# GRU solver head: block sums made already turned, weights in halves, and the first two normed tiles turned by a diagonal

## What was changed

The block sums are made directly in turned form (features on partitions): each x tile is the stationary operand, 128 of its columns at a stride of 4 at a time, and the selection matrix the moving one. The copy of the sums by ScalarE and their four transposes fall away. The two identity matmuls for y tiles 0 and 1 stand between the sums. Wk and Wo come in two DMAs each, and the products wait for halves. Tiles 0 and 1 of x1 are turned without being made first: x + beta is turned into the bank by a matmul with the identity, then (y - mean) * gamma is accumulated on it by a matmul with the diagonal of 1/std, which ScalarE builds. VectorE makes the untransposed x1 of these tiles later, behind tiles 2 and 3. Projection into the bank for tiles 2 and 3 now comes behind the turning of tiles 0 and 1. Of the warm matmuls only the first 14 and the 28 at the end stay.

```diff
-WARM = (14, 2, 3, 9, 11, 7, 28)
+WARM = (14, 28)
...
+        row_scales = add[:, SLOTS - 2:SLOTS, 0:P]
...
-        turn_banks = [p_z[3], p_rn[1], p_z[3], p_rn[2]]
+        turn_banks = [p_z[3], p_z[0], p_z[3], p_rn[2]]
...
-                sp.dma_start(wk_sb[:], wkT.rearrange("(p c) n -> p c n", c=C)).then_inc(wk_in, 16)
-                sp.dma_start(wo_sb[:], woT.rearrange("(p c) n -> p c n", c=C)).then_inc(wo_in, 16)
+                for half, landed in enumerate((wk_in, wk_rest_in)):
+                    rows = slice(half * C // 2, half * C // 2 + C // 2)
+                    sp.dma_start(wk_sb[:, rows, :], wkT.rearrange("(p c) n -> p c n", c=C)[:, rows, :]).then_inc(landed, 16)
+                for half, landed in enumerate((wo_in, wo_rest_in)):
+                    rows = slice(half * C // 2, half * C // 2 + C // 2)
+                    sp.dma_start(wo_sb[:, rows, :], woT.rearrange("(p c) n -> p c n", c=C)[:, rows, :]).then_inc(landed, 16)
...
-                act.wait_ge(rows_done, 1)
-                act.copy(block_rows[:], p_x[1][0:SUM_BLOCKS, :]).then_inc(rows_out, 1)
...
                 deviations(0)
+                act.wait_ge(rstd_ready, 1)
+                for n in range(N // SEGS):
+                    act.activation(row_scales[:, n, :], ident[:], ACT.Copy, scale=std[:, 1, n:n + 1]
+                                   ).then_inc(scales_ready, 1)
                 for n in range(N // SEGS):
                     x1_out(n)
                 deviations(2)
...
+                def centred(m):
+                    dve.scalar_tensor_tensor(out=y[:, m, :], in0=y_of(m), scalar=mv[:, m, 0:1], in1=gamma_b[:],
+                                             op0=ALU.subtract, op1=ALU.mult).then_inc(xg_ready, 1)
+
+                def scaled(m):
+                    dve.wait_ge(xg_ready, m + 1)
+                    dve.wait_ge(xb_ready, m + 1)
+                    dve.scalar_tensor_tensor(out=x1[:, m, :], in0=y[:, m, :], scalar=std[:, 1, m:m + 1],
+                                             in1=xb[:, m, :], op0=ALU.mult, op1=ALU.add).then_inc(x1_ready, 1)
+
                 moments(0)
-                normed(0)
+                dve.wait_ge(norm_in, 48)
+                dve.wait_ge(mv_ready, 2)
+                centred(0)
+                dve.wait_ge(std_ready, 1)
+                dve.reciprocal(std[:, 1, 0:2], std[:, 0, 0:2]).then_inc(rstd_ready, 1)
+                centred(1)
                 summed(2)
                 summed(3)
                 moments(2)
                 normed(2)
+                dve.wait_ge(rstd_ready, 1)
+                for m in range(N // SEGS):
+                    scaled(m)
...
                 pe.wait_ge(sel_made, 2 * N)
+                pe.wait_ge(id_made, 1)
                 for n in range(N):
                     pe.wait_ge(x_in[n], 16)
-                    last = pe.matmul(p_x[1][0:SUM_BLOCKS, :], sel[:, n, :], x_sb[:, n, :], start=(n == 0),
-                                     stop=(n == N - 1))
-                last.then_inc(rows_done, 1)
-                pe.wait_ge(id_made, 1)
-                pe.matmul(y_banks[0][:], ident[:], x_sb[:, 0, :], start=True, stop=False)
-                pe.wait_ge(rows_out, 1)
-                for c in range(C):
-                    last = pe.transpose(p_x[0][:, c * SUM_BLOCKS:c * SUM_BLOCKS + SUM_BLOCKS], block_rows[:, c:D:C],
-                                        ident[0:SUM_BLOCKS, 0:SUM_BLOCKS])
+                    for c in range(C):
+                        last = pe.matmul(p_x[0][:, c * SUM_BLOCKS:c * SUM_BLOCKS + SUM_BLOCKS], x_sb[:, n, c:D:C],
+                                         sel[:, n, :], start=(n == 0 and c == 0), stop=(n == N - 1),
+                                         skip_group_check=True)
+                    if n in (1, 2):
+                        pe.matmul(y_banks[n - 1][:], ident[:], x_sb[:, n - 1, :], start=True, stop=False)
                 last.then_inc(br_done, 1)
                 pe.wait_ge(norm_in, 32)
                 pe.matmul(p_z[0][:], ones_row[:], norm_rows[:, 0, :], start=True, stop=True).then_inc(beta_wide, 1)
-                pe.matmul(y_banks[1][:], ident[:], x_sb[:, 1, :], start=True, stop=False)
-                warm(WARM[1])
                 pe.wait_ge(br_ready, 1)
                 pe.wait_ge(wk_in, 16)
                 for c in range(C):
+                    if c == C // 2:
+                        pe.wait_ge(wk_rest_in, 16)
                     last = pe.matmul(p_x[1][0:SUM_BLOCKS, :], brT[:, c, :], wk_sb[:, c, :], start=(c == 0),
                                      stop=(c == C - 1))
                 last.then_inc(keys_done, 1)
...
                 for n in range(2):
                     pe.matmul(y_banks[n][:], exp_rows[:], values[:], start=False, stop=True).then_inc(proj_done, 1)
-                    warm(WARM[2 + n], p_z[0])
+                pe.wait_ge(xb_ready, N)
+                for n in range(N // SEGS):
+                    for c in range(C):
+                        pe.matmul(turn_banks[n][:, c * P:c * P + P], xb[:, n, c * P:c * P + P], ident[:], start=(c == 0),
+                                  stop=False, skip_group_check=True)
+
+                def turn_rows(n):
+
+                    pe.wait_ge(xg_ready, n + 1)
+                    pe.wait_ge(scales_ready, n + 1)
+                    for c in range(C):
+                        last = pe.matmul(turn_banks[n][:, c * P:c * P + P], y[:, n, c * P:c * P + P],
+                                         row_scales[:, n, :], start=False, stop=True, skip_group_check=True)
+                    last.then_inc(x1_turned, 1)
+
+                turn_rows(0)
+                turn_rows(1)
                 pe.wait_ge(key_sq, 1)
                 pe.wait_ge(key_dot, 1)
                 pe.matmul(p_x[1][:], exp_rows[:], values[:], start=True, stop=True).then_inc(proj_done, 1)
-                warm(WARM[4])
 
                 def turn_x1(n):
-                    pe.wait_ge(x1_ready, n + 1)
+                    pe.wait_ge(x1_ready, n - N // SEGS + 1)
                     if n == 2:
                         pe.wait_ge(x1T_ready, n - 1)
...
-                for n in range(N // SEGS):
-                    turn_x1(n)
-                    warm(WARM[5])
                 for i in range(TOTAL):
```

More of the change, by code:

```diff
@@ L115, in cond_resid_gru @@
         gi = sb("gi", [P, C, GATES, T])
-        block_rows = gi[0:SUM_BLOCKS, 0, 0, :]
         base16 = wih_sb[:, :, 0:2 * T].bitcast(F16).rearrange("p c (m g t) -> p m c g t", m=2, g=2)
@@ L163, in cond_resid_gru @@
         sum_bank = p_z[(TOTAL - 3) % Z_BANKS]
-        (wk_in, wo_in, wih_in, whh_in, rows_in, norm_in, bias_in, id_zero, id_made, consts, rows_blank, pads_blank, sel_made, q_made, beta_wide, gamma_wide, rows_done, rows_out, br_done,
+        (wk_in, wk_rest_in, wo_in, wo_rest_in, wih_in, whh_in, rows_in, norm_in, bias_in, id_zero, id_made, consts, rows_blank, pads_blank, sel_made, q_made, beta_wide, gamma_wide, br_done,
          br_ready, keys_done, key_sq, key_dot, key_rms, key_inv, score_made, score_wide, score_out, score_sb,
          top_made, low_made, exp_made, den_inv, exp_turned, exp_ready, values_done, values_out, proj_done, xb_ready, whh_diff_ready, steps_far, far_ready, far_within,
-         y_ready, stats_ready, mv_ready, std_ready, rstd_ready, xg_ready, x1_ready, x1_turned, x1T_ready, starts,
+         y_ready, stats_ready, mv_ready, std_ready, rstd_ready, xg_ready, scales_ready, x1_ready, x1_turned, x1T_ready, starts,
          brz_ready, whh16_ready, whh_low_ready, at_mid_ready, base_rn_done, base_z_done, bases_kept, rn_done, z_done, z_ready, seeded, grz_ready, r_ready, gi16_ready,
@@ L173, in cond_resid_gru @@
          r_moved, r_sq, r_still, r_h, r_sum, r_read, r_turned, r_out, r_stored) = [sem(n) for n in (
-            "wk_in wo_in wih_in whh_in rows_in norm_in bias_in id_zero id_made consts rows_blank pads_blank sel_made q_made beta_wide gamma_wide "
-            "rows_done rows_out br_done br_ready keys_done key_sq key_dot key_rms key_inv score_made score_wide "
+            "wk_in wk_rest_in wo_in wo_rest_in wih_in whh_in rows_in norm_in bias_in id_zero id_made consts rows_blank pads_blank sel_made q_made beta_wide gamma_wide "
+            "br_done br_ready keys_done key_sq key_dot key_rms key_inv score_made score_wide "
             "score_out score_sb top_made low_made exp_made den_inv exp_turned exp_ready values_done values_out "
             "proj_done xb_ready whh_diff_ready steps_far far_ready far_within y_ready stats_ready mv_ready "
-            "std_ready rstd_ready xg_ready x1_ready x1_turned x1T_ready starts brz_ready whh16_ready "
+            "std_ready rstd_ready xg_ready scales_ready x1_ready x1_turned x1T_ready starts brz_ready whh16_ready "
             "whh_low_ready at_mid_ready base_rn_done base_z_done bases_kept rn_done z_done z_ready seeded grz_ready r_ready gi16_ready "
@@ L765, in _ @@
                 for c in range(C):
+                    if c == C // 2:
```

(3 more changed lines are left out.)

## What the kernel has to compute

```python
block_repr = x.reshape(8, 64, D).sum(1)         # 8 blocks of 64 rows
keys = block_repr @ Wk.T
keys = keys / sqrt(mean(keys**2) + eps) * rms_weight
attn = softmax(keys @ q)                        # 8 scores
proj = (attn @ block_repr) @ Wo.T               # one row, added to all rows of x
y  = x + proj
x1 = x + (y - mean(y)) / sqrt(var(y) + eps) * gamma + beta
h[t] = GRU(x1[t], h[t-1])                       # gi = x1 @ W_ih + b_ih, gh = h @ W_hh + b_hh
out = x1 + h
```

## The kernel as it stood

| what | value |
|---|---|
| profiled execution, its own time | 232.01 us |
| its span, slowest core (all: 229.3 to 230.1) | 230.1 us |
| busy PE, VectorE (DVE), ScalarE (ACT), GpSimd (POOL) | 96%, 76%, 70%, 49% |
| chain that ended last: PE, DVE, ACT, POOL | 65%, 9%, 7%, 3% |
| granted TensorE clock, all 40 slices | 9 tenths or more |
| x tiles: four DMAs of 256 KB, issue to landing | 4.6 us (median) |
| Wk, then Wo: one DMA of 1024 KB each, issue to landing | 9.8 and 13.3 us |
| Wk and Wo issued at | 2.60 and 3.08 us |
| first matmul of x tile 0, 1 (DMA), started | 4.34 and about 5.34 us |

### Its profile

One profiled execution on the slowest core, in us unless ns is written; L12 is line 12 of the kernel. 1 busy time (PEld: TensorE's weight loads), 2 busy tenths in 40 slices (PEclk: granted clock), 3 DMA queues, 4 the chain that ended last, 5 costly groups with the idle time before them and its releaser, 6 DMA issues.

```text
span 230.1 us, 4979 instructions; the slowest of 8 cores (229.3 to 230.1 us)
## 1 busy us (share of the span) xinstructions
PE 219.9 (96%) x1656; PEld 178.9 (78%) x1656; DVE 174.2 (76%) x389; ACT 161.6 (70%) x479; POOL 113.0 (49%) x164
## 2 busy tenths in 40 slices
PE   7799999999999799999999999889999999999991
PEld 3223688888888688888888888768888888888781
DVE  3055894265768799999999686678788788888895
ACT  2006334557595888777876787988888988989992
POOL 2000002131332454445444377997778787788990
PEclk9999999999999999999999999999999999999999
DMA  5899960000000000000000000000000000000004
GB/s 140 273 314 341 343 244 0 0 3 0 1 0 0 3 0 3 3 1 3 0 3 0 3 0 3 3 0 3 0 1 4 0 3 0 3 3 0 3 0 182
DMA packets 3084, 10.84 MB, mean 47 GB/s; under 512 B 738, under 2 KB 738, under 8 KB 2804
## 3 DMA queue, kind: packets, MB, share of 16 engines
q1 hardware_dynamic: 2592, 10.49, 13.8%
q10 hardware_dynamic: 468, 0.05, 0.3%
HBM read 9.49 MB, written 1.05 MB: 46 GB/s over the span
## 4 chain that ended last, share of the span: by engine, by line
PE 65%; DVE 9%; ACT 7%; POOL 3%; issue 3%; ACTq 0%; DVEq 0%; POOLq 0%
PE p_rn L892 25%; PE p_z L892 12%; PE p_rn L860 5%; PE p_rn L879 3%; PE p_rn L881 3%; PE p_rn L850 3%; PE p_rn L852 3%; PE p_z L860 2%; DVE h_fin L670 2%; DVE h_cur L670 2%; PE p_z L852 1%; PE p_z L850 1%; PE p_z L872 1%; PE p_rn L872 1%; DVE h L682 1%
## 5 line engine op out<-in xcount | busy, mean ns | idle before, releaser
L331 POOL TENSOR_TENSOR add<-wo_sb,x_sb 128x256 f32<-128x256 f32 x88 | 63.9, 729 | 45.7 <-ACT x_sb L467 31.7
L892 PE MATMUL p_rn<-d,whh 128*128 128x256 f16 x320 | 55.1, 273 | 1.0 <-POOL d L341 0.6
L892 PE MATMUL p_rn<-h,whh 128*128 128x256 f16 x256 | 43.9, 273 | 0.2 <-DVE h L682 0.2
L892 PE MATMUL p_z<-d,whh 128*128 128x256 f16 x160 | 43.6, 272 | 0.0
L467 ACT ACTIVATE x_sb<-p_rn 128x256 f32<-128x256 f32 x88 | 33.8, 384 | 8.1 <-DVE p_rn L660 6.9
L432 ACT ACTIVATE wk_sb<-p_rn 128x256 f32<-128x256 f32 x76 | 29.3, 386 | 13.3 <-PE p_rn L892 10.8
L682 DVE TENSOR_TENSOR_SCAN h_cur<-p_z,h_cur,add 128x256 f32<-128x256 f32 x40 | 29.6, 747 | 10.1 <-POOL add L331 9.1
L892 PEld LDWEIGHTS p_rn<-d,whh 128*128 128x128 f16 x320 | 30.3, 98 | 6.9 <-POOL d L341 2.1
L660 DVE TENSOR_TENSOR p_rn<-p_rn,gi 128x256 f32<-128x256 f32 x80 | 34.1, 426 | 1.9
L892 PE MATMUL p_z<-h,whh 128*128 128x256 f16 x128 | 34.9, 272 | 0.0
L315 POOL CAST gi_sb<-gi 128x512 f16<-128x512 f32 x8 | 4.9, 613 | 59.1 <-DVE gi L623 59.1
(11 more groups left out here) (167 smaller groups left out, 384.7 us busy)
## 6 DMA issues: line engine op xcount, KB each, us to landing
wih_sb<-w_ih SPq DMA_DIRECT2D x4, 768.0 KB, 16.6
whh_sb<-w_hh SPq DMA_DIRECT2D x4, 768.0 KB, 22.4
x_sb<-x SPq DMA_DIRECT2D x4, 256.0 KB, 4.6
wk_sb<-wkT SPq DMA_DIRECT2D x1, 1024.0 KB, 9.8
wo_sb<-woT SPq DMA_DIRECT2D x1, 1024.0 KB, 13.3
out<-xb SPq DMA_DIRECT2D x4, 256.0 KB, 2.2
q_b<-q ACTq DMA_DIRECT2D x1, 16.0 KB
rw_b<-rms_w ACTq DMA_DIRECT2D x1, 16.0 KB
```

The costliest lines, as they stand in the source:

```text
L331: pool.tensor_tensor(add[:, i % SLOTS, :], zc[:, i % SLOTS, :], nt[:, i % SLOTS, :], ALU.mult).then_inc(add_ready, 1)
L892: last = pe.matmul(places[g], whh16[:, h, columns(g)], states_of(i, h)[:, h, s], start=False, stop=(n == C - 1), skip_group_check=True)
```

## Measured

The kernel now needs 2.1% more time.

The changed kernel takes 237.56 us (median; 237.17 to 238.39) beside 232.59 us for the kernel before, run with it on the same chip: 4.97 us more, a ratio of 1.0212, 95% interval 1.0192 to 1.0233. The profiled core (core 5, the slowest) has a span of 236.1 us where the one of before had 230.1 us.

The account below looks back on a forecast made before the run. The prediction took a chain of small steps in the first 36 us as the bound, with TensorE busy throughout behind it. Gains of 1.4 us up to the keys and 0.6 us after made 2.0 us: 230.8 us, range 229.7 to 232.4.

Parts of the forecast that it names:

- a full clock through the head: Up to the keys: matmuls priced at full rate, 1.0 us a 512-wide product, beta 1.1 us, no term for a lower clock.
- A pass with x stationary costs 0.11 us: Block sums in the head: a float32 pass of 128 columns about 0.11 us, so turned sums cost 0.9 us a tile.
- The keys 1.4 us earlier: First part, up to the keys: copy and transposes go, y matmuls move between the sums; 1.4 us taken as the gain.
- The order of the sum: Head before the keys, from 5.3 us: sums, y, sums, y, sums, beta, ending at about 11.3 us.
- the 12.9 us assumed: Weight loading before the keys: the other half of Wk still lands near 12.9 us.
- The second part worth 0.6 us: From first products to the last tile's transposes: these end at 35.6 us instead of 36.23 us, so only 0.6 us survives.
- the 0.44 us: Last tile's four transposes: priced at 0.44 us for four float32 passes of 128 columns.
- the way to the other side: Head: slow stationary-x passes, later keys, delayed tiles 2 and 3, clock falling without warm matmuls; about 234.2 us, slower chance 0.07.
- The late tiles of VectorE (1.5 us): Behind tiles 2 and 3: VectorE's two late tiles, 1.5 us, delay the first gates, which TensorE does not yet need.

## Looking back

### Why the prediction was wrong

**The cause, and the first step that failed: a full clock through the head.** The forecast priced y, beta and the keys at full clock and put nothing in its sum for a lower one. Block sums made with x as the stationary operand stream only 8 columns a pass, and under them TensorE's clock does not stay at 2.4 GHz: in four cores of the profiled execution it fell to 1.2 GHz at 7.3 to 7.8 us, in the other four, by the trace's record, it had never risen, and in all eight it was full again only at 18 to 21.5 us. In the slowest core each of the three 512-wide pairs behind the sums (y twice, beta) then takes 2.05 us instead of 1.02 us, and the eight passes of the keys 5.48 us instead of 3.60 us: 3 x 1.0 + 1.9 = 4.9 us. Measured by itself: with only the selection matrix padded to 128 columns, the same instructions in the same order, the loss against the kernel before went from 4.97 us to 0.86 us; with neighbouring columns of x as the stationary operand the same padding was worth 5.8 us. With the turned sums alone the kernel lost 5.66 us; with the row sums put back and all the rest of the change kept it took 232.22 us beside 232.20 us. The Trainium skill (TensorE: Matmul & The Clock Gate, What's actually happening) says that activity releases the throttle and the two states are 1.2 and 2.4 GHz; these traces agree with the two states (0.50 and 1.00 in the record), and they show the low one while PE's row is busy 4.00 of 4.00 us (8 to 12 us).

**A pass with x stationary costs 0.11 us: wrong, the second step that failed, a term of the sum.** The price was taken from transposes of neighbouring columns. Here the stationary operand took every fourth float32, and a pass started every 0.22 us at full clock; its weight load shows 326 ns against 192 ns for a plain one of the same shape. That made 1.74 us of sums a tile instead of 0.9 us. Neighbouring columns of x, with the padding kept, took 0.9 us a tile and the kernel from 0.86 us above the kernel before to 1.67 us below it. The Trainium skill (SBUF — State Buffer, Door 1: The DMA port swizzle) says that SBUF has 16-byte lines and that "each access that crosses to a new line pays a penalty"; every fourth float32 is one line each, and the 326 ns beside 192 ns agree with a penalty. The same passage calls a stride of 4 float32 free, which the 326 ns do not bear out. No other stride was run, so that the lines are the reason is not shown.

**The keys 1.4 us earlier: wrong.** They ended at 23.12 us instead of 16.88 us, by the two steps above. The order of the sum was sound (its terms from 5.3 us add up to 11.1 us, not 11.3 us, which changes nothing here): with both costs taken away, by padding and neighbouring columns, they ended at 15.23 us, 1.65 us earlier than before, and Wk's second half was there at 13.35 us against the 12.9 us assumed. That kernel took 230.97 us.

**The second part worth 0.6 us: right in mechanism, too large.** The forecast said that the projection for tiles 2 and 3, now behind the turning of tiles 0 and 1, eats most of the earlier first product. It does, as the kernel with the row sums put back shows: counted from the keys' end, the first item's products start 1.0 us earlier, the last tile is ready 0.7 us later (0.4 us was forecast), and the second item starts only 0.2 us earlier. The last tile's transposes also took 0.66 us, alone behind a wait, and not the 0.44 us of a queue that was full; the forecast took the 0.44 us.

**The missing blank matmuls.** The forecast named a falling clock as the way to the other side, at 234.2 us with a chance of 0.07, but blamed slow passes together with the missing blank matmuls of the head. Those matmuls were not what mattered: without the ones behind the keys the row-sum version held its time, and with them kept the turned sums lost 5.66 us. The forecast did not ask what a clock that follows activity makes of 16 to 32 passes of 8 columns.

**The late tiles of VectorE (1.5 us).** The forecast called them harmless. In the row-sum version they lay ahead of the first gates (1.41 us from 35.43 us on) and the time was unchanged; they were not run by themselves.

### What to carry to other kernels

Before swapping operands so that a wide tile becomes stationary and a thin one moves, count the moving columns: a stretch of thin passes can halve the clock, or keep it from rising, for all that stands behind it, even with PE busy throughout. Zero columns as padding cost next to nothing here, where the strided weight load was the longer of the two (the first 16 passes took 3.7 us with 8 columns and 3.8 us with 128), and the clock then rose and stayed up in seven cores of eight, in all eight once the passes were short. Let the stationary operand be neighbouring elements, and move the stride into the layout of the other matrix's load. Take the price of a pass from a row of the same access pattern, not of the same shape alone.

### What was not expected of the hardware

- In four cores the clock went to half while PE's row was busy without a gap, and it did not go in the kernel before with 0.61 us of idle time in the same 2 us.
- Once down, it stayed down through 12 us of full work: in core 5 it read 0.50 from 8 to 20 us, with four 512-wide passes of y and two of beta in it, and came back only during the keys' products.
- A 128 x 128 float32 weight load showed 192 ns (plain) and 326 ns (every fourth element) at full clock, and 332 and 330 ns where the clock was mostly half: there the stride cost little (1.57 and 1.68 us of sums a tile).
- Every one of these kernels starts at half clock, whatever the view reads: the 14 blank matmuls at its start take 3.17 us (0.23 us each), where nine later ones take 1.15 us (0.13 us each). The trace's own record of the clock begins at its first rise, and the view prints 1.00 where there is no record. In the kernel before, the record begins between 3.9 and 5.8 us in all eight cores. Core 1 shows the rise at 5.57 us, in four passes of 2.57 us and four of 1.88 us:

```profile
4.16 2.57 PE L743 MATMUL p_z<-x_sb,sel 128*8 128x512 f32 x4
7.07 1.88 PE L743 MATMUL p_z<-x_sb,sel 128*8 128x512 f32 x4 [0.34 <-DMA x_sb<-x]
```

In cores 0, 2, 6 and 7 of the changed kernel the record begins at 19.5 to 20.6 us, and with 8 columns and neighbouring columns of x at 19.7 to 20.5 us in all eight cores. Core 0 of the changed kernel, windows and PE's timeline:

```profile
8.00:10.00 2.00, 2.00 (x5) 0.97 (x5) 0.00 (x0) 0.00 (x0) 0.00 (x0) 1.00 1.09 264
```

```profile
8.03 2.06 PE L773 MATMUL p_rn<-x_sb,ident 128*128 128x512 f32 x2
```

It reads 1.00 over a pair that took 2.06 us, the length of half clock, and the core's span (235.2 us) is as long as the others'. The Trainium skill (TensorE: Matmul & The Clock Gate, Seeing it yourself) calls such records unreliable; here the recorded rises and falls agree with the lengths of the passes, and only the stretch without a record misleads. The length of a known matmul is the surer sign.
